# Order of work in the first cross-attention group of a fused decoder layer

## The diff under test

It changes only orders. In the first cross group ScalarE takes the first bank's four exponentials ahead of the queries' copy in slots 1 to 3, as it already did in slot 0 of later groups. In slot 3 of that group VectorE makes the low part of the last self-attention pair's output (a_out_low) behind the copies of the transposed weights and not ahead of them, and the two halves of the last self-attention projection's eviction (y_out, a bias addition from PSUM) are parted: the first stands ahead of the copy of the keys, the second stays where both were. In the second cross group ScalarE's rounding of the merged weights (merged_high) stands at the end of slots 3 to 6, no longer 4 to 7.

```diff
@@ ScalarE, b_slot
-                ahead = s == 0 and not first and not drain
+                ahead = 1 <= s <= LAG if first else s == 0 and not drain
...
-                if merging and s in (4, 5, 6, 7):
-                    merged_high(s - 4)
+                if merging and s in (3, 4, 5, 6):
+                    merged_high(s - 3)
@@ VectorE
-            def y_out(g):
+            def y_out(g, halves=range(2)):
...
-                for j in range(2):
+                for j in halves:
@@ VectorE, b_slot
-                if first and 1 <= s <= LAG:
+                if first and 1 <= s < LAG:
                     a_out_low(NP * G + s - 1 - LAG)
                 if lagged:
...
                     for hh in range(2):
                         V.tensor_copy(aT_sb[:, GB * hh:GB * hh + GB, :].rearrange("p a t -> p (a t)"),
                                       pT_ps[hh][:, :]).then_inc((b_pT0, b_pT)[hh], 1)
+                if first and s == LAG:
+                    a_out_low(NP * G - 1)
...
+                    if first and s == LAG:
+                        y_out(G, (0,))
                     if first and s in (4, 7):
                         round_y(G, (s - 4) // 3)
                     b_k_rows(g, s)
...
                 if first and s == LAG:
-                    y_out(G)
+                    y_out(G, (1,))
```

## The computation

```python
# self-attention, 16 heads of 64, every result rounded by trunc(x * 4096) / 4096
q, k, v = (make_fxp(tohd(t)) for t in split(x @ w_qkv.T))
attn = make_fxp(softmax(make_fxp(q @ k.T * 64 ** -0.5)))
x = x + make_fxp(make_fxp(attn @ v) @ w_proj.T + b_proj)
# cross-attention over 128 context rows of 128 columns, 16 heads of 64, not rounded
scores = (xn @ Wq) @ (ctx @ Wk).T * 64 ** -0.5
x = x + softmax(scores) @ (ctx @ Wv) @ Wo + bo
# feed-forward, twice: relu(h @ wi.T + (h @ A.T) @ B.T) @ wo.T, each times top_k_values[k], both added to x
```

## Where the time went without the edit

| | before |
|---|---|
| time, median of 3 runs | 647.48 us |
| profiled execution's own time | 647.54 us |
| span of its profile | 645.7 us |
| TensorE (PE) busy | 635.5 us, 98% |
| VectorE (DVE) busy | 502.9 us, 78% |
| ScalarE (ACT) busy | 413.8 us, 64% |
| GpSimd (POOL) busy | 350.4 us, 54% |
| share of TensorE in the chain that ended last | 92% |
| granted TensorE clock | 1.0 of full speed |

### One profiled run, no edit

How to read it: one execution, slowest core, us unless ns; L and a number is a source line. 1 busy time by engine, 2 the same in 40 slices (tenths; PEclk the granted TensorE clock), 3 DMA queues, 4 the chain that set the end, 5 groups by cost and what they waited for, 6 DMA issues and landing times.

```text
span 645.7 us, 16043 instructions
## 1 busy us (share of the span) xinstructions
PE 635.5 (98%) x5339; PEld 549.3 (85%) x5339; DVE 502.9 (78%) x976; ACT 413.8 (64%) x1454; POOL 350.4 (54%) x745
## 2 busy tenths in 40 slices
PE   9899999999999999999999999999999999999998
PEld 4688888888888888887888888888888888888987
DVE  4888789988998889976777777766667758888765
ACT  2688888888888888876555557465655453444432
POOL 4997476666676566865587766555356532010100
DMA  7955000000000000032100000000000000000010
GB/s 218 376 238 197 0 3 2 2 1 0 0 0 0 0 1 0 16 131 66 47 2 17 3 2 1 18 2 3 1 0 0 0 1 2 1 34 12 20 35 32
DMA packets 10437, 23.93 MB, mean 37 GB/s; under 512 B 1666, under 2 KB 6066, under 8 KB 9490
## 3 DMA queue, kind: packets, MB, share of 16 engines
q1 hardware_dynamic: 7794, 14.63, 6.6%
q0 software_dynamic: 1872, 7.87, 3.5%
q10 hardware_dynamic: 720, 0.79, 0.4%
HBM read 21.19 MB, written 2.10 MB: 36 GB/s over the span
## 4 chain that ended last, share of the span: by engine, by line
PE 92%; DVE 3%; ACT 3%; issue 1%; POOL 0%; DVEq 0%; ACTq 0%; POOLq 0%
PE bank L561 21%; PE bank L563 20%; PE bank L562 20%; PE bank L759 5%; PE bank L649 5%; PE bank L747 5%; PE bank L735 5%; PE bank L626 5%; PE bank L615 3%; PE bank L579 2%; PE bank L568 1%; PE bank L880 1%; ACT e_sb L1040 1%; DVE ri L1192 1%; DVE hid L1436 0%
## 5 line engine op out<-in xcount | busy, mean ns | idle before, releaser
L438 POOL TENSOR_SCALAR p_f<-e_sb,rsum 128x128 f32<-128x128 f32 x256 | 91.0, 373 | 85.2 <-DVE rsum L1381 84.8
L346 POOL TENSOR_SCALAR p_int<-e_sb,rsc 128x128 int16<-128x128 f32 x256 | 106.8, 434 | 6.7 <-issue 6.2
L1040 ACT ACTIVATE e_sb<-bank,neg_max 128x128 f32<-128x128 f32 x256 | 90.3, 385 | 4.0 <-DVE neg_max L1337 4.0
L953 ACT ACTIVATE sgn<-bank 128x512 bf16<-128x512 f32 x96 | 54.5, 606 | 34.5 <-PE bank L563 34.4
L968 ACT ACTIVATE e_sb<-si 128x128 f32<-128x128 int16 x256 | 76.5, 316 | 0.0
L1192 DVE SCALAR_TENSOR_TENSOR ri<-sgn,bank 128x512 int16<-128x512 bf16 x96 | 63.4, 685 | 14.2 <-ACT sgn L953 12.7
L1058 ACT ACTIVATE q_sb<-bank 128x512 f32<-128x512 f32 x32 | 19.2, 600 | 75.5 <-PE bank L563 75.5
L1040 ACT ACTIVATION_READ_ACCUMULATOR e_sb<-bank,neg_max 128x1 f32 x256 | 57.8, 226 | 0.0
L968 ACT ACTIVATION_READ_ACCUMULATOR e_sb<-si 128x1 f32 x256 | 53.1, 207 | 0.0
L561 PE MATMUL bank<-xnT_hi,wqk_lo 128*128 128x512 f32 x128 | 52.8, 413 | 0.0
L563 PE MATMUL bank<-xnT_hi,wqk_hi 128*128 128x512 f32 x128 | 50.2, 392 | 0.0
(11 more groups left out here) (154 smaller groups left out, 2118.4 us busy)
## 6 DMA issues: line engine op xcount, KB each, us to landing
wB_raw<-in_wB SPq DMA_DIRECT2D x1, 3072.0 KB, 13.7
wB_hi<-in_wB POOLq DMA_DIRECT2D x1, 3072.0 KB, 11.3
wqk_raw<-in_wqk SPq DMA_DIRECT2D x8, 256.0 KB, 7.6
wqk_hi<-in_wqk POOLq DMA_DIRECT2D x7, 256.0 KB, 8.2
x_sb<-in_x SPq DMA_DIRECT2D x3, 512.0 KB, 19.9
out<-x_sb SPq DMA_DIRECT2D x6, 256.0 KB, 2.3
wp_raw<-in_wp SPq DMA_DIRECT2D x1, 1024.0 KB, 14.9
wp_hi<-in_wp POOLq DMA_DIRECT2D x1, 1024.0 KB, 9.1
```

The costliest lines, as they stand in the source:

```text
L346: i = nc.gpsimd.tensor_scalar(p_int[:, half, t, :], e_sb[:, half, t, :], rsc[:, half, t:t + 1], -0.5, ALU.mult, ALU.add)
L438: i = nc.gpsimd.tensor_scalar(p_f[:, half, t, :], e_sb[:, half, t, :], rsum[:, half, t:t + 1], 0.0, ALU.mult, ALU.add)
L953: nc.scalar.activation(sgn[:, m % 2, :], proj_ps[m % 2][:, :], ACT.Sign).then_inc(a_sgn, 1)
L1040: last = nc.scalar.activation(e_sb[:, (s - 1) % 2, t, :], s_ps[hh][:, (t % 4) * P:(t % 4 + 1) * P], ACT.Exp, bias=neg_max[:, t:t + 1], sca ...
```

## On the chip

About level: a run takes 0.27% less time than it did.

The changed kernel takes 645.49 us (median of 8 runs, 644.91 to 646.93) against 647.52 us for the one before (8 runs, 646.78 to 647.78). The ratio is 0.9973, with a 95% interval of 0.9962 to 0.9983: faster by 2.0 us, or 0.3%. The granted TensorE clock is 1.0 of full speed in both.

What follows compares the result with a forecast made beforehand. TensorE was taken to bound the kernel, so only its waits could pay: 1.3 + 0.25 - 0.1, about 1.4 us or 0.2%, giving 646.1 us, range 645.5 to 647.0.

Steps and rivals of the forecast that it cites:

- The main cause: Slots 1 and 2, first cross group: TensorE's two waits for exponentials ahead of the scores go, about 1.3 us.
- the strongest rival: Later queries' copy holds keys' block in slots 1 to 3, low part holds slot 3's projection 0.68 us; kernel takes 648.0 us.
- The eviction: Slot 4: with one of two evictions (1.24 us together at slot 3's end) moved to idle time, 0.25 us comes back.
- The merged weights' rounding: Second cross group: this rounding is off TensorE's path, so moving it gives nothing.
- The step that was mis-sized: slot 3: Slot 3: the low part behind the copies frees the values' block but holds the projection; loss stays, larger by about 0.1 us.

## Afterwards

### Why the prediction was right, and where its sum was off

**The outcome.** I forecast 646.1 us, a gain of 1.4, and the kernel takes 645.49, a gain of 2.0 (ratio 0.9973, 0.9962 to 0.9983). A slot below is the work on one pair of heads, measured from the first matmul of one slot's scores to the first of the next slot's. The main cause is the one forecast: in slots 1 and 2 of the first cross group TensorE waited 1.3 us for ScalarE's exponentials ahead of the scores, and no longer does. The reorder that removes the wait has ScalarE take four of the eight exponentials ahead of the queries' copy. With it alone, slots 1 and 2 went from 7.66 and 7.72 us to 6.96 and 6.95, and the kernel took 646.05 us against 647.31. With all the rest of the change and without this reorder, the two slots took 7.65 and 7.70 us, the waits of 1.3 us were back, and the kernel took 646.65 us; by the medians that is a gain of 0.66 us, of which the slots show 0.35, and the interval of the ratio holds 1.

**Why the reorder frees time.** ScalarE used to idle up to 1.54 us until TensorE had made the queries, and then had their copy, the transposed weights and eight exponentials in a row ahead of the scores. The first four need only the scores and extrema of the slot before. Placed in the idle stretch, they take no time that anyone waits for. The queries' copy comes later for it, 3.52 us after the start of slot 1 and not 3.20, and the keys' block did not wait for it, as forecast: it begins 5.15 us after the start of slot 1 in both kernels. So the first half of the strongest rival I had named, that this copy holds the keys' block, fell. Its second half, that the projection waits for the low part in slot 3, came in part: that wait is listed with 0.20 us and not 0.68. In slots 1 and 2 the trace now shows no wait of TensorE (6.96 us busy of 6.96), and the scores follow the product with the values in 1.02 and 1.03 us, where it was 1.72 and 1.78.

**The eviction.** I forecast 0.25 us in slot 4, by moving one of two evictions (1.24 us together) to a time when VectorE was idle. Slot 4 went from 7.62 to 7.37 us, and with both evictions put back together it took 7.63. VectorE's copies of the transposed weights begin 2.54 us after the slot's start and no longer 2.82, and TensorE's values' block, which needs the first of them, no longer waits.

**The merged weights' rounding.** I forecast nothing. With it put back (in the same kernel as the evictions), the last slot of the second group took 8.41 us and the one behind it 7.98, as with it moved.

**The step that was mis-sized: slot 3.** I held that moving the low part (the subtraction for the last self-attention pair's output) behind the transposed weights' copies only changes which wait ends there, worth nothing. It was worth 0.39 us: with the low part put back ahead, slot 3 took 8.21 us, with it behind 7.82. The outcome of slot 3 was still near the forecast (7.82 against 7.76 before, where I expected 0.1 more), and that was luck: what the move gives offsets what the tighter slots cost, and I had sized both wrongly. With the exponentials ahead and the low part left where it was, slot 3 lost 0.46 us (8.22), not 0.1. Two parts of that cost show in the trace. VectorE's rounding now comes ahead of the extrema without a gap, so these begin 1.35 us after the slot's start and no longer 1.16; I had expected this one. And the low part took 0.92 us where it ran first, while GpSimd was still at its divisions, against 0.68 us behind the copies, with GpSimd done; this I had not seen. The 0.19 and the 0.24 us make up nearly all of the 0.46. The difference of 0.24 us is also a part of the 0.39 that the move was worth, as far as the timelines tell; no run isolates it.

The Trainium skill's page "SBUF — State Buffer", section "Who interferes with whom", says that a VectorE instruction with two SBUF inputs contends with a GpSimd instruction that reads SBUF, that the contention is an exclusive lock on a shared pair of ports, and that the order of issue decides which of the two is blocked. The trace agrees so far: the low part reads two SBUF tiles, and its 0.92 us fell on the last division, which reads SBUF. The order of issue no run here shows.

**The sum.** By the slots the change gives 1.65 us (30.76 to 29.11 over slots 1 to 4), where my terms gave 1.3 + 0.25 - 0.1 = 1.45, which I had rounded down to 1.4. The waits' removal gave 1.46 by the slots' lengths and slot 3 cost 0.06, so these two terms were both a little too cautious. The 1.3 us was the listed idle time (0.63 and 0.69), which counts from the modelled end of the matmul in front; by the starts the two waits were 0.70 and 0.76 us. The other 0.38 us of the measured 2.03 lie in no slot that the change touches. The interval of the ratio, 1.1 to 2.5 us, holds 1.65, and the time ahead of the first scores alone differs by up to 0.67 us between profiles. The two part changes also gained more by the medians than by the slots, 0.25 us with the reorder alone and 0.31 with all but it. Whether these 0.25 to 0.38 us are more than scatter stays open.

### What to carry to other kernels

Where an engine idles for one input and then has a row of work ahead of someone's wait, look for the part of the row that doesn't need that input and put it first: here this order alone took two waits of about 0.7 us off TensorE. Measure such a wait by the starts of matmuls, not by the listed idle time or a full busy column: slot 4 was listed as busy for all of its 7.62 us and still gave 0.25. Check what the tightened slot collides with next, since the first slot that waits on another engine gives part back (0.46 us here), and price each move again in the presence of the others: the VectorE moves were worth 0.35 us by the slots without the reorder and 0.64 with it. A move whose wait seems only to change place should be priced by the later place, which may need the data later than the first one.

### What the runs showed of the hardware that I had not expected

VectorE's subtraction of two SBUF tiles of 512 columns has a length that depends on GpSimd. With the low part of slot 3 put back ahead of the copies it took 0.92 us, where its start met GpSimd's last division, and in the changed kernel 0.68 us, behind the divisions. It isn't slowed whenever they overlap: in the kernel before, the low part of slot 3 took 0.68 us at 303.13 us, in the midst of eight divisions, and there those took longer, 3.34 us against 2.80 in the changed kernel, where the subtraction came after them. All of that is in one division: these are the shortest, the median and the longest of the eight in ns, first in the kernel before and then with the low part put back ahead.

```profile
L438 POOL TENSOR_SCALAR p_f<-e_sb,rsum x8: 367/370/902, 301.1 to 304.0; 128x128 f32<-128x128 f32 x8
```

```profile
L438 POOL TENSOR_SCALAR p_f<-e_sb,rsum x8: 372/373/373, 298.8 to 301.2; 128x128 f32<-128x128 f32 x8
```

In these two cases one of the two engines paid, 0.24 us on VectorE or 0.53 us on GpSimd. Both can: in slot 1 of the changed kernel the low part took 0.89 us at 287.23 us and a self-attention division beside it 0.80, and TensorE waited for neither. What decides which one pays is not shown; the instructions are the same, and only their phase differed.
